# A causal linear-attention layer with a gated feed-forward on one core: prefix states summed by a scan on VectorE, both heads of a unit in one operation, the output projection moved ahead of the state product

## The chip, the cores and the metric

The kernel runs on one core of one Trainium2 chip. A core has TensorE (PE, matmuls, with weight loads shown as PEld), VectorE (DVE), ScalarE (ACT), GpSimd (POOL), and SyncE (SP), which here only issues transfers. The metric is the device time of one execution in microseconds. The profile is of one execution.

## The reference

For 16 sequences (batches) of 512 tokens with 128 features:

```
xn  = layernorm(x)
q, k, v = xn Wq^T, xn Wk^T, xn Wv^T          # 16 heads of 64
q, k scaled by 1 / (largest norm over the tokens of the head)
num = cumsum(v) + einsum(q, cumsum(k v^T))   # causal, over the tokens
den = (1 .. n)  + einsum(q, cumsum(k))
s   = (num / den) Wo^T + bo
g   = silu(FFN(xn))                          # hidden 384, gated with silu
out = x + s * g
```

## The kernel before, in words

Every product is made of three matmuls: both operands are split into a part "hi" (rounded to 16 bits) and a rest "lo", and hi·hi, hi·lo and lo·hi are added in PSUM.

**Batches and units.** The outer loop runs over 16 batches, the inner one over t = 0 to 7, the pairs of heads. One turn is a unit, u = 8b + t; there are 128. The tokens of a batch lie in four chunks of 128. In unit u the queries and keys of the *next* unit n = u + 1 are projected, and the attention of unit u is computed:

- `scores`: k^T q within each chunk, for both heads, into the two banks of `b_s` (L620).
- `make_weights`, `copy_weights`, `split_weights`, once for each head h: VectorE adds a constant and masks (`weights`, L1065), ScalarE rounds to `w_hi` (L870), GpSimd subtracts (`w_lo`, L426). GpSimd's `invert_norms(n)` (the power -1/2, L419) stands between its two `split_weights`.
- `norms`, `reduce_norms`, `spread_norms`, `norms_of_heads`, `invert_norms`: the largest norms of q and k of unit n. VectorE's `reduce_norms` (L1082, L1084) stands between the weights of head 0 and of head 1.
- `states`: for chunks j = 0 to 2, k^T v of chunk j (`k_tok` comes by a transposing DMA). The moving operand is repeated 3 - j times, so that it is added to the state of every later chunk: 198, 132 and 66 columns (L603), six matmuls of each. ScalarE copies the sum from PSUM to `state_hi` (L876), VectorE subtracts (`state_lo`, L1104).
- `sums_before` (L629) writes the cumulated values into the banks of the scores; `attend_before` (L640) adds q times the states of the chunks before; `attend_own` (L647, once for each head) adds weights times values. Then `normalise` divides on VectorE (L1075, L1077).
- `project_out(u - 2)` (L543 to L545 into `b_y`) projects the outputs of two units earlier, turned by DMA. It stands between the two `attend_own`.
- In between stand the values of later units (`values`, `b_x`), a piece of the feed-forward in `b_n` (a `ffn_gate` or `ffn_up` in t = 0 to 5, none in t = 6, all of `ffn_down` in t = 7), `turn_mixed` in t = 2, `sum_xn` in t = 3 and `sum_values` in t = 5 and 6. The last three stand between `attend_before` and `attend_own`.

**What sets the order.** The program of each engine is written out by hand, one list for each engine, with counting semaphores between them. Each engine executes its list in order, so that an instruction that waits holds everything behind it. The banks of `b_s` serve both scores and outputs: the scores of unit u + 1 wait for `normalise(u)`. Before the loop stands a head (loads, scales of the weights, the first projections and the values of half 0), behind it a tail.

## Time and profile before

| | |
|---|---|
| median of 3 runs | 1084.15 us (1083.97 to 1090.87) |
| the profiled execution | 1084.34 us, span 1082.6 us |
| PE busy | 1003.6 us, 93% |
| VectorE, ScalarE, GpSimd busy | 75%, 68%, 60% |
| mean granted clock of TensorE | 0.986 |

The time of the execution is 1.7 us more than its span. Busy time is an average over the whole program; what a wait costs has to be read where it stands in a unit, which the chain of waits shows: for every moment the instruction, or the wait, on which the end depended.

### The profile page before, as it was taken

The numbers are of one execution on the slowest core, as the hardware profiler recorded it, in microseconds if no ns is written. First come the engines' busy times: TensorE is split into PE (matmuls) and PEld (weight loads), VectorE is DVE, ScalarE is ACT, GpSimd is POOL, SyncE is SP. The second block draws the span as 40 slices with busy tenths as digits, with TensorE's granted clock in tenths as the row PEclk, the third lists the DMA queues.
The fourth block names the chain that finished last, engine by engine and source line by source line (L and its number), as shares of the span: only waits on it lengthen the run. The fifth ranks groups of instructions, "written<-read, shape, count | busy, mean of one in ns | idle before, by whom it ended". The sixth has DMA issues, their size and how long they took to land.

```text
span 1082.6 us, 38185 instructions
## 1 busy us (share of the span) xinstructions
PE 1003.6 (93%) x15050; PEld 587.4 (54%) x15050; DVE 810.4 (75%) x1816; ACT 739.4 (68%) x1345; POOL 645.8 (60%) x664
## 2 busy tenths in 40 slices
PE   5689999999999999999999999999999999999995
PEld 2345555555555555555555555555556555555553
DVE  6877777877777777787777778777777777777763
ACT  4566766776777766767766767667777677677662
POOL 4555656665665665665655656655656556566564
PEclk8989999999999999999999999999999999999998
DMA  4122343524334242332424234262433434243332
GB/s 133 29 60 60 63 92 57 106 53 97 65 63 95 58 96 59 71 88 62 96 58 99 58 69 93 57 100 58 79 81 63 92 58 97 60 73 78 60 81 56
DMA packets 289906, 80.45 MB, mean 74 GB/s; under 512 B 263104, under 2 KB 289344, under 8 KB 289728
## 3 DMA queue, kind: packets, MB, share of 16 engines
q1 hardware_dynamic: 289728, 78.00, 35.9%
q8 instruction: 121, 1.98, 0.8%
q14 instruction: 57, 0.47, 0.2%
HBM read 11.08 MB, written 4.19 MB: 14 GB/s over the span
## 4 chain that ended last, share of the span: by engine, by line
PE 72%; DVE 10%; issue 9%; DMA 3%; POOL 3%; SPq 2%; ACT 1%; POOLq 0%; ACTq 0%; DVEq 0%
PE b_s L647 8%; PE b_s L620 7%; PE b_t L603 6%; PE b_n L587 5%; PE b_s L640 5%; PE b_n L593 3%; PE b_n L543 3%; PE b_n L544 3%; PE b_n L545 3%; PE b_s L629 3%; PE b_y L543 2%; PE b_y L544 2%; PE b_y L545 2%; PE b_x L543 2%; DVE weights L1065 2%
## 5 line engine op out<-in xcount | busy, mean ns | idle before, releaser
L426 POOL TENSOR_TENSOR w_lo<-weights,w_hi 128x512 f16<-128x512 f32 x256 | 296.7, 1159 | 398.5 <-ACT w_hi L870 398.4
L1065 DVE SCALAR_TENSOR_TENSOR weights<-b_s,causal 128x512 f32<-128x512 f32 x256 | 176.7, 690 | 74.4 <-PE b_s L620 72.4
L870 ACT ACTIVATE w_hi<-weights 128x512 f16<-128x512 f32 x256 | 161.2, 630 | 64.0 <-DVE weights L1065 63.5
L839 ACT ACTIVATE q_sq<-b_q 128x512 f32<-128x512 f32 x128 | 76.4, 597 | 157.3 <-PE b_q L545 157.3
L1094 DVE SCALAR_TENSOR_TENSOR q_lo<-b_q,norm_inv,q_hi 128x512 f16<-128x512 f32 x128 | 96.1, 751 | 85.5 <-ACT q_hi L851 85.5
L432 POOL TENSOR_TENSOR o_lo<-o,o_hi 128x512 f16<-128x512 f32 x128 | 148.3, 1159 | 1.8 <-ACT o_hi L883 1.8
L851 ACT ACTIVATE q_hi<-b_q,norm_inv 128x512 f16<-128x512 f32 x128 | 87.9, 687 | 48.5 <-POOL norm_inv L419 48.3
L647 PE MATMUL b_s<-v_hi,w_hi 128*128 128x66 f16 x1024 | 120.0, 194 | 0.1
L647 PE MATMUL b_s<-v_lo,w_hi 128*128 128x66 f16 x1024 | 119.2, 193 | 0.0
L647 PE MATMUL b_s<-v_hi,w_lo 128*128 128x66 f16 x1024 | 118.4, 193 | 0.0
L647 PEld LDWEIGHTS b_s<-v_hi,w_hi 128*128 128x128 f16 x1024 | 93.7, 97 | 31.4 <-issue 12.8
L603 PE MATMUL b_t<-v_hi,k_tok 128*64 128x198 f16 (+2 forms) x1536 | 91.7, 225 | 12.1 <-issue 9.8
L647 PEld LDWEIGHTS b_s<-v_lo,w_hi 128*128 128x128 f16 x1024 | 94.6, 97 | 15.0
L620 PE MATMUL b_s<-q_hi,k_hi 64*128 64x128 f16 x1024 | 94.3, 219 | 8.8 <-DVE o L1077 8.8
L1099 DVE SCALAR_TENSOR_TENSOR k_lo<-b_k,norm_inv,k_hi 128x512 f16<-128x512 f32 x128 | 95.0, 742 | 0.0
L647 PEld LDWEIGHTS b_s<-v_hi,w_lo 128*128 128x128 f16 x1024 | 94.8, 97 | 0.0
L587 PE MATMUL b_n<-q_sq,head_sum 128*32 128x256 f32 x512 | 81.0, 388 | 14.3 <-ACT q_sq L839 1.3
L620 PE MATMUL b_s<-q_hi,k_lo 64*128 64x128 f16 x1024 | 93.2, 217 | 0.0
L620 PE MATMUL b_s<-q_lo,k_hi 64*128 64x128 f16 x1024 | 93.2, 217 | 0.0
L419 POOL TENSOR_TENSOR norm_inv<-norm_sq,minus_half 128x2 f32<-128x2 f32 x128 | 89.1, 696 | 5.4 <-DVE norm_sq L1089 5.4
L1077 DVE TENSOR_TENSOR o<-b_s,rden 128x512 f32<-128x512 f32 x128 | 88.5, 691 | 4.4
L1055 DVE SCALAR_TENSOR_TENSOR v_lo<-b_x,v_hi 128x512 f16<-128x512 f32 x125 | 86.4, 691 | 5.8 <-ACT v_hi L863 0.2
(218 smaller groups left out, 2870.5 us busy)
## 6 DMA issues: line engine op xcount, KB each, us to landing
x_in<-X SPq DMA_DIRECT2D x16, 256.0 KB, 4.2
x_res<-X SPq DMA_DIRECT2D x16, 256.0 KB, 4.3
out<-out_sb SPq DMA_DIRECT2D x16, 256.0 KB, 3.0
k_tok<-k_hi SPq DMA_TRANSPOSE x128, 2.3
k_tok<-k_lo SPq DMA_TRANSPOSE x128, 2.4
oT_hi<-o_hi SPq DMA_TRANSPOSE x128, 2.5
oT_lo<-o_lo SPq DMA_TRANSPOSE x128, 2.4
wv<-WvT SPq DMA_DIRECT2D x1, 512.0 KB, 4.1
```

Source lines behind the costliest of these rows:

```text
L419: pool.tensor_tensor(norm_inv[:, :], norm_sq[:, :], minus_half[:, 0:2], ALU.pow)\
L426: pool.tensor_tensor(w_lo[:, h], weights[:, h], w_hi[:, h], ALU.subtract).then_inc(w_lo_ready[h], 1)
L432: pool.tensor_tensor(o_lo[:, u % 2], o[:, u % 2], o_hi[:, u % 2], ALU.subtract)\
L587: mm = pe.matmul(norms_ps_view[32 * g:32 * g + 32], head_sum[:, :], sq[:, (g % 2) * (N // 2):(g % 2 + 1) * (N // 2)], start=True, stop=True)
L603: mm = pe.matmul(st_ps[h * DH:(h + 1) * DH, j:3], k_tok[:, k_part, j, h * DH:(h + 1) * DH], moving.to_broadcast([P, 3 - j, VE]), start=(j ...
L620: mm = pe.matmul(b_s_both[:, h, cols], k_part[rows, cols], q_part[rows, u % 2, cols], start=(p == 0), stop=(p == 2), skip_group_check=True)
L647: mm = pe.matmul(o_bank(h)[:, c], w_part[:, h, c], v_part[:, half, c, 2 * pair + h, :], start=False, stop=(c == C - 1 and p == 2), skip_gr ...
L870: act.activation(w_hi[:, h], weights[:, h], ACT.Copy).then_inc(w_hi_ready[h], 1)
L1065: dve.scalar_tensor_tensor(out=weights[:, h], in0=b_s_both[:, h].rearrange("p (c q) -> p c q", c=C), scalar=W_SCALE, in1=causal_all, op0=A ...
L1077: dve.tensor_tensor(o[:, u % 2].rearrange("p c h e -> p h c e"), o_banks[:, :, :, 0:DH], rden[:, :, :, :].to_broadcast([P, 2, C, DH]), ALU ...
L1094: dve.scalar_tensor_tensor(out=q_lo[:, n % 2], in0=b_q[:, :], scalar=norm_inv[:, 0:1], in1=q_hi[:, n % 2], op0=ALU.mult, op1=ALU.subtract) ...
L1099: dve.scalar_tensor_tensor(out=k_lo[:, :], in0=b_k[:, :], scalar=norm_inv[:, 1:2], in1=k_hi[:, :], op0=ALU.mult, op1=ALU.subtract).then_in ...
```

## The change

Per unit:

- The matmuls of `states` no longer repeat their moving operand: each chunk's product goes to its own place, with the three chunks interleaved column by column, 18 matmuls of 66 columns. A scan on VectorE (`sum_states`) then forms the running sums over the chunks: state = state * carry + new, where carry is 0 at each first chunk. It reads PSUM and `carry`, and writes `state_sums` in SBUF. `state_hi` and `state_lo` are formed from there.
- `weights`, `w_hi` and `w_lo` are each made for both heads in one instruction of 1024 elements in place of two of 512. On VectorE `reduce_norms` now stands behind it, on GpSimd `invert_norms` stands ahead of it.
- `project_out(u - 2)` moves from between the two `attend_own` to ahead of `attend_before`.

In the head and in unit 0: the scale of the columns of Wo (`scale_of_columns`) and its two predecessors on GpSimd and ScalarE move from unit 0 into the head, `ln_statistics(1)` and `ln_moments(1)` move behind the weights and states of unit 0, and the second half of the scale of Wv and two groups of values change places with projections and norms. At the end, the last unit's outputs are turned by TensorE and split from PSUM, where two transposing DMAs did it.

On VectorE, unit t = 3 of batch 1, from `normalise` of the unit before (`rden`, `o`) to the rest of the keys (`k_lo`). `b_n` is the bank of the norms, `norm_cols` and `norm_sq` lead to `invert_norms`. Before:

```order
L1075 RECIPROCAL rden<-b_s 128x8
L1077 TENSOR_TENSOR o<-b_s,rden 128x2x4x64
L1065 SCALAR_TENSOR_TENSOR weights<-b_s,causal 128x512
L1082 TENSOR_REDUCE b_n<-b_n 128x1
L1084 TENSOR_TENSOR norm_cols<-b_n,norm_pick 128x4
L1065 SCALAR_TENSOR_TENSOR weights<-b_s,causal 128x512
L1089 TENSOR_REDUCE norm_sq<-b_n 128x2
L1055 SCALAR_TENSOR_TENSOR v_lo<-b_x,v_hi 128x8x64
L1104 TENSOR_TENSOR state_lo<-b_t,state_hi 128x198
L1094 SCALAR_TENSOR_TENSOR q_lo<-b_q,norm_inv,q_hi 128x512
L1099 SCALAR_TENSOR_TENSOR k_lo<-b_k,norm_inv,k_hi 128x512
```

Now:

```order
L1103 RECIPROCAL rden<-b_s 128x8
L1105 TENSOR_TENSOR o<-b_s,rden 128x2x4x64
L1092 SCALAR_TENSOR_TENSOR weights<-b_s,causal 128x1024
L1110 TENSOR_REDUCE b_n<-b_n 128x1
L1112 TENSOR_TENSOR norm_cols<-b_n,norm_pick 128x4
L1117 TENSOR_REDUCE norm_sq<-b_n 128x2
L1082 SCALAR_TENSOR_TENSOR v_lo<-b_x,v_hi 128x8x64
L1134 SCALAR_TENSOR_TENSOR state_sums<-carry,b_t 128x198
L1139 TENSOR_TENSOR state_lo<-state_sums,state_hi 128x198
L1122 SCALAR_TENSOR_TENSOR q_lo<-b_q,norm_inv,q_hi 128x512
L1127 SCALAR_TENSOR_TENSOR k_lo<-b_k,norm_inv,k_hi 128x512
```

The second `weights` has gone from between `norm_cols` and `norm_sq`, the first is of 1024 elements and ahead of the reduction; `state_sums` is new behind `v_lo`, and `state_lo` takes both operands from SBUF.

On GpSimd, around the turn from t = 0 to t = 1 of batch 1 (`gate_up` is the scale of the feed-forward's gate). Before:

```order
L426 TENSOR_TENSOR w_lo<-weights,w_hi 128x512
L419 TENSOR_TENSOR norm_inv<-norm_sq,minus_half 128x2
L426 TENSOR_TENSOR w_lo<-weights,w_hi 128x512
L432 TENSOR_TENSOR o_lo<-o,o_hi 128x512
L452 TENSOR_TENSOR gate_up<-gate,out_up 128x512
L426 TENSOR_TENSOR w_lo<-weights,w_hi 128x512
L419 TENSOR_TENSOR norm_inv<-norm_sq,minus_half 128x2
L426 TENSOR_TENSOR w_lo<-weights,w_hi 128x512
```

Now:

```order
L426 TENSOR_TENSOR norm_inv<-norm_sq,minus_half 128x2
L433 TENSOR_TENSOR w_lo<-weights,w_hi 128x1024
L440 TENSOR_TENSOR o_lo<-o,o_hi 128x512
L460 TENSOR_TENSOR gate_up<-gate,out_up 128x512
L426 TENSOR_TENSOR norm_inv<-norm_sq,minus_half 128x2
L433 TENSOR_TENSOR w_lo<-weights,w_hi 128x1024
L440 TENSOR_TENSOR o_lo<-o,o_hi 128x512
L453 TENSOR_TENSOR xs_lo<-xn,xs_hi 128x512
```

`norm_inv` no longer stands between two `w_lo`, but ahead of the one `w_lo` of 1024 elements.

The diff, cut to what matters:

```diff
@@ -186,7 +188,9 @@
         norms_ps_view = b_n[:, 0:N // 2]
         spread_ps = b_n[:, 256:260]
         norm_max_ps = b_n[:, 262:263]
-        st_ps = b_t[:, 0:3 * VE].rearrange("p (c e) -> p c e", c=3)
+        col_sums = b_t[:, 384:512]
+        st_ps = b_t[:, 0:3 * VE].rearrange("p (e c) -> p c e", c=3)
+        state_sums_view = state_sums[:, :].rearrange("p (e c) -> p c e", c=3)
 
         wv_in = sem("wv_in")
         wq_in = sem("wq_in")
...
@@ -419,11 +426,12 @@
                 pool.tensor_tensor(norm_inv[:, :], norm_sq[:, :], minus_half[:, 0:2], ALU.pow)\
                     .then_inc(norm_inv_ready, 1)
 
-            def split_weights(u, h):
-                pool.wait_ge(w_hi_ready[h], u + 1)
+            def split_weights(u):
+                pool.wait_ge(w_hi_ready, u + 1)
                 if some(2 * u):
                     pool.wait_ge(o_ps, 2 * u)
-                pool.tensor_tensor(w_lo[:, h], weights[:, h], w_hi[:, h], ALU.subtract).then_inc(w_lo_ready[h], 1)
+                pool.tensor_tensor(w_lo[:, :, :, :], weights[:, :, :, :], w_hi[:, :, :, :], ALU.subtract)\
+                    .then_inc(w_lo_ready, 1)
 
             def outputs_lo(u):
                 pool.wait_ge(o_hi_ready, u + 1)
@@ -474,6 +482,9 @@
             pool.memset(ones_r[:, :].bitcast(F32), 1.0).then_inc(pool_const, 1)
             pool.memset(v_hi[:, :, :, :, DH:VE], 1.0).then_inc(v_filled, 1)
             pool.memset(v_lo[:, :, :, :, DH:VE], 0.0).then_inc(v_filled, 1)
+            carry_view = carry[:, :].rearrange("p (e c) -> p e c", c=3)
+            pool.memset(carry_view[:, :, 0:1], 0.0).then_inc(carry_filled, 1)
+            pool.memset(carry_view[:, :, 1:3], 1.0).then_inc(carry_filled, 1)
             pool.memset(vs[:, :, :, :], 0.0).then_inc(rows_filled, 1)
             pool.memset(chunk_rows[:, :, :], 0.0).then_inc(rows_filled, 1)
             pool.memset(chunk_count[:, :], 0.0).then_inc(rows_filled, 1)
...
@@ -599,11 +613,8 @@
                 for j in range(3):
                     for p, (k_part, v_part) in enumerate(((0, v_hi), (0, v_lo), (1, v_hi))):
                         for h in range(2):
-                            moving = v_part[:, half, j, 2 * pair + h, :].rearrange("p (o e) -> p o e", o=1)
-                            mm = pe.matmul(st_ps[h * DH:(h + 1) * DH, j:3],
-                                           k_tok[:, k_part, j, h * DH:(h + 1) * DH],
-                                           moving.to_broadcast([P, 3 - j, VE]),
-                                           start=(j == 0 and p == 0), stop=(j == 2 and p == 2),
+                            mm = pe.matmul(st_ps[h * DH:(h + 1) * DH, j], k_tok[:, k_part, j, h * DH:(h + 1) * DH],
+                                           v_part[:, half, j, 2 * pair + h, :], start=(p == 0), stop=(p == 2),
                                            skip_group_check=True)
                 mm.then_inc(state_ps, 1)
 
...
-            qk_weights(1)
             project_qk(0)
+            spread_scale(1)
             sum_xn(0)
+            v_weights(1)
+            values(0, 0, 0, first_banks[0])
             norms(0)
+            pe.wait_ge(scale_step, 1)
+            values(0, 0, 1, first_banks[1])
             spread_norms(0)
-            v_weights(1)
-            pe.wait_ge(scale_step, 1)
+            pe.wait_ge(xc_lo_ready, 1)
+            scale_of_columns()
             pe.wait_ge(wv_scaled, 2)
-            for c in range(C):
+            for c in range(2, C):
                 values(0, 0, c, first_banks[c])
+            pe.wait_ge(col_step, 1)
             sum_values(0, 0)
             pe.wait_ge(rows_ready, 3)
-
-            def scale_of_columns():
-                pe.wait_ge(wo_sq_ready, 1)
-                for t in range(NP):
-                    mm = pe.matmul(b_y[:, 0:P], ones_b[:, :], wo_sq[:, t, :], start=(t == 0), stop=(t == NP - 1),
-                                   skip_group_check=True)
-                mm.then_inc(col_sq_ps, 1)
 
             def body(b, first, last):
...
@@ -805,6 +827,11 @@
                     if t == 7:
                         ffn_down(b)
 
+                    if first and t == 2:
+                        pe.wait_ge(wo_hi_ready, 1)
+                        pe.wait_ge(wo_lo_ready, 1)
+                    if not (first and t < 2):
+                        project_out(u - 2)
                     attend_before(u)
                     if t == 0 and first:
                         sum_values(0, 1)
@@ -816,17 +843,15 @@
                         sum_values(b + 1, t - 5)
 
                     attend_own(u, 0, half, pair)
-                    if first and t == 0:
-                        scale_of_columns()
-                    if first and t == 2:
-                        pe.wait_ge(wo_hi_ready, 1)
-                        pe.wait_ge(wo_lo_ready, 1)
-                    if not (first and t < 2):
-                        project_out(u - 2)
                     attend_own(u, 1, half, pair)
 
             batches(body)
             project_out(NB * NP - 2)
+            pe.wait_ge(o_ready, NB * NP)
+            for c in range(C):
+                mm = pe.transpose(b_q[:, c * P:(c + 1) * P],
+                                  o[:, (NB * NP - 1) % 2, c].rearrange("p h e -> p (h e)"), ident[:, :])
+            mm.then_inc(oT_ps_last, 1)
             project_out(NB * NP - 1)
...
                     act.wait_ge(o_ps, 2 * u)
-                act.activation(w_hi[:, h], weights[:, h], ACT.Copy).then_inc(w_hi_ready[h], 1)
+                act.activation(w_hi[:, :, :, :], weights[:, :, :, :], ACT.Copy).then_inc(w_hi_ready, 1)
 
             def copy_state(u):
-                act.wait_ge(state_ps, u + 1)
+                act.wait_ge(state_sums_ready, u + 1)
                 if some(u):
                     act.wait_ge(o_ps, 2 * u)
-                act.activation(state_hi[:, :, :], st_ps, ACT.Copy).then_inc(state_hi_ready, 1)
+                act.activation(state_hi[:, :, :], state_sums_view, ACT.Copy).then_inc(state_hi_ready, 1)
 
             def copy_outputs(u):
                 act.wait_ge(o_ready, u + 1)
...
                         copy_values(0, t - 4, NP * b + 5 + t, 16 * b + 8, b_x[:, :])
-                    copy_weights(u, 1)
                     copy_state(u)
                     if more:
                         scale_q(n)
                         scale_k(n)
                     if first and t == 0:
                         copy_sums(0, 1)
-                        act.wait_ge(wo_scaled, 1)
-                        act.activation(wo_sq[:, :, :], wo_s[:, :, :], ACT.Square).then_inc(wo_sq_ready, 1)
                     if t == 1 and not last:
                         copy_rows(b + 1)
                     if first and t == 1:
...
@@ -1056,13 +1083,14 @@
                                          scalar=V_BACK, in1=v_hi[:, half, c, :, 0:DH], op0=ALU.mult,
                                          op1=ALU.subtract).then_inc(v_lo_ready, 1)
 
-            causal_all = causal[:, :].rearrange("p (o q) -> p o q", o=1).to_broadcast([P, C, P])
-
-            def make_weights(u, h):
-                dve.wait_ge(scores_ps, 2 * u + h + 1)
+            causal_all = causal[:, :].rearrange("p (o q) -> p o q", o=1).to_broadcast([P, 2 * C, P])
+
+            def make_weights(u):
+                dve.wait_ge(scores_ps, 2 * u + 2)
                 if some(u):
-                    dve.wait_ge(w_lo_ready[h], u)
-                dve.scalar_tensor_tensor(out=weights[:, h], in0=b_s_both[:, h].rearrange("p (c q) -> p c q", c=C),
+                    dve.wait_ge(w_lo_ready, u)
+                dve.scalar_tensor_tensor(out=weights[:, :, :, :].rearrange("p h c q -> p (h c) q"),
+                                         in0=b_s_both[:, :, :].rearrange("p h (c q) -> p (h c) q", c=C),
                                          scalar=W_SCALE, in1=causal_all, op0=ALU.add, op1=ALU.mult)\
                     .then_inc(weights_ready, 1)
 
@@ -1099,9 +1127,16 @@
                 dve.scalar_tensor_tensor(out=k_lo[:, :], in0=b_k[:, :], scalar=norm_inv[:, 1:2], in1=k_hi[:, :],
                                          op0=ALU.mult, op1=ALU.subtract).then_inc(k_lo_ready, 1)
 
+            def sum_states(u):
+                dve.wait_ge(state_ps, u + 1)
+                if some(u):
+                    dve.wait_ge(state_hi_ready, u)
+                dve.tensor_tensor_scan(state_sums[:, :], carry[:, :], b_t[:, 0:3 * VE], 0.0, ALU.mult, ALU.add)\
+                    .then_inc(state_sums_ready, 1)
+
             def split_state(u):
                 dve.wait_ge(state_hi_ready, u + 1)
-                dve.tensor_tensor(state_lo[:, :, :], st_ps, state_hi[:, :, :], ALU.subtract).then_inc(state_lo_ready, 1)
+                dve.tensor_tensor(state_lo[:, :, :], state_sums_view, state_hi[:, :, :], ALU.subtract).then_inc(state_lo_ready, 1)
 
             def mix(b):
                 dve.wait_ge(y_part, (b + 1) * NP)
...
@@ -1255,9 +1293,6 @@
                         normalise(u - 1)
                     if t in (2, 4, 6):
                         multiply_up(b, t // 2 - 1)
-                    if t == 0 and first:
-                        ln_statistics(1)
-                        ln_moments(1)
                     if t == (1 if first else 0) and not last:
                         ln_apply(b + 1)
                     if t == 2 and not first:
@@ -1265,22 +1300,24 @@
                     if t == 5 and b + 2 < NB:
                         ln_statistics(b + 2)
                         ln_moments(b + 2)
-                    make_weights(u, 0)
+                    make_weights(u)
                     if more:
                         reduce_norms(n)
-                    make_weights(u, 1)
                     if more:
                         norms_of_heads(n)
                     if t < 4:
                         split_values(1, t, NP * b + 5 + t, b_x[:, :])
                     elif not last:
                         split_values(0, t - 4, NP * b + 5 + t, b_x[:, :])
+                    sum_states(u)
                     split_state(u)
                     if more:
                         split_q(n)
                         split_k(n)
                     if first and t == 0:
                         split_sums(0, 1)
+                        ln_statistics(1)
+                        ln_moments(1)
                     if first and t == 1:
                         scale_columns()
                         weights_lo(wq_p, wq, 0, halves[1], wq_hi_ready, wq_lo_ready, 2)
@@ -1294,6 +1331,10 @@
 
             batches(body)
             normalise(NB * NP - 1)
+            dve.wait_ge(oT_hi_last, 1)
+            last_turned = (NB * NP - 1) % 2
+            dve.tensor_tensor(oT_lo[:, last_turned], b_q[:, :].rearrange("p (c q) -> p c q", c=C),
+                              oT_hi[:, last_turned], ALU.subtract).then_inc(oT_lo_last, 1)
             mix(NB - 1)
             add_residual(NB - 1)
 
```

## Rows read from the trace of the kernel before

**Rows 1.** The page, busy time: engine, us busy (share of the span) xinstructions.

```profile
PE 1003.6 (93%) x15050; PEld 587.4 (54%) x15050; DVE 810.4 (75%) x1816; ACT 739.4 (68%) x1345; POOL 645.8 (60%) x664
```

**Rows 2.** The chain of waits, two batches 14 apart: start us, us, engine tile line.

```profile
108.62 0.78 PE b_s L620 x24
...
1010.28 0.78 PE b_s L620 x24
```

**Rows 3.** The chain of waits, one whole unit (t = 1 of batch 7).

```profile
503.49 0.78 PE b_s L620 x24
...
505.77 0.37 PE b_n L593 x2
...
506.14 0.64 PE b_t L603 x18
...
507.75 0.45 PE b_s L640 x18
...
508.20 0.47 PE b_s L647 x12
...
509.31 0.36 PE b_s L647 x12
...
509.68 0.22 PE b_q L543
```

**Rows 4.** The chain of waits, pieces of units t = 2, 5 and 6.

```profile
515.68 0.59 PE b_t L699 x4
...
537.00 0.38 PE b_n L593 x2
...
547.68 0.33 PE b_t L543
```

**Rows 5.** Timeline of VectorE, mid-kernel: start us, us, engine line operation, shapes [idle before].

```profile
504.30 0.69 DVE L1065 SCALAR_TENSOR_TENSOR weights<-b_s,causal 128x512 f32<-128x512 f32 x1 [1.13 <-PE b_s L620]
...
507.24 0.36 DVE L1104 TENSOR_TENSOR state_lo<-b_t,state_hi 128x198 f16<-128x198 f32 x1
...
533.50 0.69 DVE L1077 TENSOR_TENSOR o<-b_s,rden 128x512 f32<-128x512 f32 x1
...
535.72 0.69 DVE L1065 SCALAR_TENSOR_TENSOR weights<-b_s,causal 128x512 f32<-128x512 f32 x1
```

**Rows 6.** Groups by line and shape: xcount | busy us, mean ns | idle before.

```profile
L1236 DVE TENSOR_TENSOR wo_t<-wo_s,col_down 128x1024 f32<-128x1024 f32 x1 | 1.2, 1226 | 0.0
...
L987 ACT ACTIVATE wo_hi<-wo_t 128x1024 f16<-128x1024 f32 x1 | 1.1, 1056 | 2.7 <-DVE wo_t L1236 2.7
...
L502 POOL TENSOR_TENSOR wu_lo<-wu,wu_hi 128x384 f16<-128x384 f32 x1 | 0.9, 906 | 0.0
...
L863 ACT ACTIVATE v_hi<-b_x 128x512 f16<-128x512 f32 x125 | 74.3, 595 | 15.4 <-PE b_x L545 12.3
...
L1055 DVE SCALAR_TENSOR_TENSOR v_lo<-b_x,v_hi 128x512 f16<-128x512 f32 x125 | 86.4, 691 | 5.8 <-ACT v_hi L863 0.2
...
L876 ACT ACTIVATE state_hi<-b_t 128x198 f16<-128x198 f32 x128 | 41.0, 320 | 9.7 <-PE b_t L603 9.5
```

**Rows 7.** Timeline of GpSimd: two steps mid-kernel, two in the head.

```profile
506.85 0.70 POOL L419 TENSOR_TENSOR norm_inv<-norm_sq,minus_half 128x2 f32<-128x2 f32 x1
...
507.51 1.16 POOL L426 TENSOR_TENSOR w_lo<-weights,w_hi 128x512 f16<-128x512 f32 x1
...
31.65 1.89 POOL L505 TENSOR_TENSOR wo_s<-wo,scale_up 128x1024 f32<-128x1024 f32 x1
...
54.62 2.30 POOL L530 TENSOR_TENSOR wo_lo<-wo_t,wo_hi 128x1024 f16<-128x1024 f32 x1 [3.56 <-ACT wo_hi L987]
```

**Rows 8.** Timeline of VectorE in the head.

```profile
30.74 0.96 DVE L1018 TENSOR_TENSOR ln_dev<-ln_stats 128x4 f32<-128x4 f32 x1
...
31.74 1.81 DVE L1021 SCALAR_TENSOR_TENSOR ln_gap<-ln_gap 128x4 f32<-128x4 f32 x1
...
54.87 2.61 DVE L1134 SCALAR_TENSOR_TENSOR wk_lo<-wk,qk_scale,wk_hi 128x512 f16<-128x512 f32 x1
```

79 lines of the change are left out of this document (53 added, 26 removed).

## The prediction

> **What bounds the kernel now.** I read the page first. TensorE is busy 93% of the span [rows 1]. The chain of waits says what one round costs: from the scores of unit 0 of batch 1 to those of unit 0 of batch 15, 14 batches, it takes 1010.28 - 108.62 = 901.66 us, 64.40 a batch and 8.05 a unit [rows 2]. In a plain unit the chain stays on TensorE from the scores at 503.49 to the next projection at 509.68 [rows 3]: nothing else comes last there. The projections behind it are six matmuls of 0.22 (L543 to L545, 512 columns each), 1.3 us, so the round is 7.49. The reader is to see that the other engines only just come in time: GpSimd's second `w_lo` ends at 507.51 + 1.16 = 508.67 [rows 7], and the `attend_own` that needs it starts at 509.31, 0.64 later [rows 3]. Less work for TensorE pays only while this slack lasts, so I follow the new chain through the other engines.
>
> All times below are counted from the start of a unit's scores. TensorE's are from [rows 3] unless another group is named.
>
> **States on TensorE.** 18 matmuls of 66 columns take the place of 18 of 198, 132 and 66. The nearest row is L640, 18 matmuls of 66 columns in 0.45, its first hand-off included; today's is 0.64. At best 0.26 is gained (writing with a stride of three columns may take some back, at most all of it). Whether it counts depends on what follows.
>
> **Both heads' weights on VectorE.** `weights` starts at 0.81 (504.30 [rows 5]). An instruction of 1024 elements took 1.23 on VectorE against 0.69 for 512 [rows 5, 6]: +0.54. Behind it are `reduce_norms` and, on TensorE, `spread_norms`. Where VectorE set the pace before, the norms' product started 537.00 - 535.72 = 1.28 after the weights did [rows 4, 5]. It will start 1.28 + 0.54 = 1.82 after them, at 2.63. TensorE is ready for it at 505.77 - 503.49 = 2.28, so it now stands for 0.35.
>
> **The norms on to GpSimd.** `spread_norms` takes 0.37. Then come `norm_sq` on VectorE and two hand-offs, for which I take 0.28 (an estimate: a small instruction and twice the 0.05 to 0.1 that a hand-off takes). `invert_norms` starts at 3.28. It used to stand behind the first `w_lo`; now it stands ahead of the only one. From its start to the next instruction of GpSimd is 507.51 - 506.85 = 0.66 [rows 7], so `w_lo` starts at 3.94. `w_hi`, 1.06 for 1024 elements [rows 6], is there by 0.81 + 1.23 + 0.03 + 1.06 = 3.13 and does not count.
>
> **`w_lo` of 1024.** The same shape and types took 2.30 once [rows 7], the upper bound, as it may have begun with a wait. The lower comes from the slope: 384 elements 0.91 [rows 6], 512 elements 1.16 [rows 7], so 0.25 for 128, and 1.16 + 4 x 0.25 = 2.17. I take 2.17: `w_lo` ends at 6.11. Before, two of 1.16 with `norm_inv` between them ended at 5.18.
>
> **The scan and the state.** VectorE's `sum_states` stands behind `split_values`: `v_hi` follows `w_hi` (3.13 + 0.55), then `v_lo`, 0.69 [rows 6], to 4.4. The trace has no scan. The lower bound is 0.36, the same 198 elements in `state_lo` [rows 5]; the upper is 1.23, five times as many elements [rows 6]. I take 0.36. With `state_hi`, 0.32 [rows 6], `state_lo` is asked for at 5.1, or at 6.0 at the upper bound: both are while `w_lo` runs on GpSimd (3.94 to 6.11), so the scan's own length falls out of the sum.
>
> **Two operands in SBUF.** This is the step that costs most. `state_lo` used to read PSUM and SBUF; it now reads `state_sums` and `state_hi`, both in SBUF, as does no VectorE instruction that meets `w_lo` now. The head shows such instructions beside GpSimd: `ln_gap`, four elements, took 1.81, and ended at 33.55, when `wo_s` on GpSimd ended at 31.65 + 1.89 = 33.54 [rows 7, 8]. `wk_lo`, 512 elements, took 2.61 and ended at 57.48, while `wo_lo` ended at 56.92 [rows 7, 8]. They stood until GpSimd's instruction was over, then took 0.01 for 4 elements and 0.56 for 512. For 198 I interpolate 0.22: `state_lo` ends at 6.11 + 0.22 = 6.33.
> The Trainium skill has it as a rule (SBUF — State Buffer, Who interferes with whom): a VectorE instruction with two inputs in SBUF and a GpSimd instruction that reads SBUF shut each other out for the whole length of the one that started first. By that rule the time is the forecast below; with a change of operands that costs nothing it would be that of rival B.
>
> **The rest of the round.** `state_lo` to `attend_before`: 507.75 - 507.60 = 0.15 [rows 3, 5]; TensorE would be there by 3.00 + 0.45 + 0.97 (sums and feed-forward, from 506.78 to 507.75) + 0.64 (`project_out`) = 5.1, so the moved projection only fills a wait of 1.4. `attend_before` runs from 6.48 to 6.93, both `attend_own` to 7.77 (0.47 + 0.37), the projections to 9.06. There the next scores start; `k_lo` and `normalise` come before that. **The plain round grows from 7.49 to 9.06.**
>
> By unit: t = 0, 1, 4: 9.06. In t = 7 `ffn_down` (nine matmuls of 0.22 to 0.25 for three) brings TensorE to `attend_before` at about 6.5, so 9.06 too. t = 2: + 0.59 for `turn_mixed` [rows 4], behind the wait, so it counts in full: 9.65. t = 3: six short matmuls, half of an `attend_own`: 9.25. t = 5 and 6: `sum_values`, 0.33 + 2 x 0.22 = 0.77 [rows 4]: 9.83. In t = 5 the statistics of the next batch come first on VectorE, weights start 535.72 - 533.50 = 2.22 after `o` [rows 5], `o` about 0.3 behind the outputs: 7.77 + 0.3 + 2.22 = 10.29 instead of 9.06 + 0.81 = 9.87: + 0.4, so 10.2. The sum is 75.2 a batch, 10.8 more than 64.4. Times 16: +173 us.
>
> **Head and tail.** In the head VectorE no longer stands 0.96 and 1.81 in moments ahead of the first weights [rows 8], and unit 0 is rid of the column sums and of ScalarE's square ahead of them (1.06 for that size [rows 6]). Between nothing and 12 us; I take 7. The tail turns the last outputs by TensorE instead of DMA, but behind `project_out(126)`, which still waits for its DMA: 0, within 2.
>
> **Sum.** The profiled execution's own time is 1084.3 (span 1082.6 and 1.7 around it); the median of the runs, 1084.15, is the same. 1084 + 173 - 7 = **1250 us**.
>
> **The rivals.**
> - **B, the two SBUF operands cost nothing.** For it: the stalls of the head were in a few single instructions. Against it: both ended to the hundredth, or by their own length, after GpSimd did. `attend_own` then waits for `w_lo` alone, 6.16, and the plain round is 6.16 + 0.84 + 1.29 = 8.29. `attend_before` ends at 6.1 (state_lo at 5.1 + 0.36, + 0.15 + 0.45), so t = 2 to 3 and 5 to 7 give 8.8, 8.4, 9.4, 9.0 and 8.85; 69.3 a batch, + 4.9. 1084 + 78 - 7 = 1155.
> - **C, faster.** The place is `attend_own`'s wait for `w_lo`. Were `w_lo` and `state_lo` ready when TensorE arrives (5.1 for the state, 5.5 for the weights), TensorE would stay the bound and gain 0.2 to 0.26 in each of 128 units: 1084 - 33 - 7 = 1044. It decides from a `w_lo` of 1.5 us or less for 1024 elements. For it: TensorE fills 93% and its work shrinks. Against it: 2.30 and the slope of 2.0 ns an element.
> - **D, the clock.** TensorE stands about 1.7 us of 9 instead of hardly at all. If the granted clock falls to its lower level in part of the units, the 3.7 us of TensorE on the round (scores, norms, `attend_before`, `attend_own`, projections) double there: in one unit of ten, + 47, 1297.
> - **E, GpSimd goes on with `o_lo`** (1.16) before VectorE gets its turn. + 1.1 in each unit: about 1390. Against it: `ln_dev` ended at 31.70, although `wo_s` was already queued behind and started at 31.65 [rows 7, 8].
>
> **The numbers.** Forecast 0.64, B 0.16, D 0.06, E 0.06, C 0.05; 0.03 for something unforeseen. The forecast's own range is 1215 to 1285: the `w_lo` of 2.30 adds 17, a larger or absent head gain and the interpolated 0.22 the rest. To hold 8 in 10 the range has to reach to B: 1150 to 1290. Faster by over 1% (about what a measurement tells from no change) has C's 0.05 and a little of the rest, 0.06; within 1% 0.02, as no case lies there; slower 0.92.
>
> **What would show it.** In the changed kernel's trace: `w_lo` of 2.2 to 2.3 us, following `norm_inv` without a gap; `state_lo` far longer than 0.36, up to 1.4, ending 0.2 after `w_lo`; TensorE's idle time before L651 (`attend_before`), about 1.4 a unit, and before `spread_norms`, 0.35; L616's states at 0.4 to 0.45. A `state_lo` of 0.36 means B. No idle time ahead of `attend_before` or `attend_own` means C. A mean granted clock under 0.95 means D. Wrong would be, above all, a POOL instruction of 1024 elements that is not twice one of 512, or an instruction of VectorE that gets its second operand all the same.

## The result, and the profile after

| | before | changed |
|---|---|---|
| median | 1084.86 us (4 runs) | 1281.23 us (1280.04 to 1282.46, 4 runs) |
| ratio | | 1.180, 95% interval 1.176 to 1.184 |
| span of the profiled execution | 1082.6 us | 1280.0 us |
| mean granted clock | 0.986 | 0.979 |

The change makes the kernel slower by 18%, 196 us; 1250 were forecast, in a range of 1150 to 1290. The page of the changed kernel, busy time as in [rows 1], then its chain by engine and its groups by line:

```profile
PE 1019.2 (80%) x15054; PEld 582.6 (46%) x15054; DVE 933.3 (73%) x1817; ACT 723.6 (57%) x1217; POOL 642.2 (50%) x537
...
PE 34%; DVE 34%; issue 19%; ACT 11%; POOL 1%; DMA 1%; ACTq 0%; SPq 0%; DVEq 0%; POOLq 0%
...
L433 POOL TENSOR_TENSOR w_lo<-weights,w_hi 128x1024 f16<-128x1024 f32 x128 | 272.7, 2130 | 4.1 <-ACT w_hi L895 4.1
L1092 DVE SCALAR_TENSOR_TENSOR weights<-b_s,causal 128x1024 f32<-128x1024 f32 x128 | 156.7, 1224 | 86.8 <-PE b_s L631 84.8
...
L1139 DVE TENSOR_TENSOR state_lo<-state_sums,state_hi 128x198 f16<-128x198 f32 x128 | 128.0, 1000 | 69.0 <-ACT state_hi L901 69.0
...
L901 ACT ACTIVATE state_hi<-state_sums 128x198 f16<-128x198 f32 x128 | 60.1, 469 | 156.2 <-DVE state_sums L1134 156.2
```

TensorE has about the same work as before (1019 us for 1004), but fills 80% of the span, not 93%. The chain runs over VectorE as much as over TensorE. `state_lo` takes 1.00 on the mean; the same 198 elements took 0.36 [rows 5]. The profile counts an instruction that stands as busy: some 81 of the 123 us by which VectorE's busy time grew are this. GpSimd is not busier (642 us for 646), and yet its `w_lo` of 2.13 sets the round. The two waits of TensorE that this makes (engine, tile, line, who ended it: us in total, times, longest):

```profile
PE b_s L651 <- DVE state_lo L1139: 147.6, 112, 1.9
...
PE b_n L607 <- DVE norm_cols L1112: 60.1, 126, 1.2
```

The first is the wait of `attend_before` for `state_lo`, the second that of `spread_norms` for VectorE. A plain unit in the chain, to be laid beside [rows 3]:

```profile
592.11 0.82 PE b_s L631 x24
...
592.96 1.24 DVE weights L1092
...
595.18 0.59 ACT v_hi L888
...
596.40 0.57 DVE state_sums L1134
...
596.99 0.48 ACT state_hi L901
...
597.49 0.98 DVE state_lo L1139
598.47 0.14 issue
598.61 0.45 PE b_s L651 x18
599.06 0.84 PE b_s L658 x24
```

Why `state_lo` takes 0.98 stands in the timeline, first GpSimd, then VectorE:

```profile
596.10 2.13 POOL L433 TENSOR_TENSOR w_lo<-weights,w_hi 128x1024 f16<-128x1024 f32 x1
598.18 1.28 POOL L440 TENSOR_TENSOR o_lo<-o,o_hi 128x512 f16<-128x512 f32 x1
```

```profile
596.40 0.56 DVE L1134 TENSOR_TENSOR_SCAN state_sums<-carry,b_t 128x198 f32<-128x198 f32 x1
597.49 0.97 DVE L1139 TENSOR_TENSOR state_lo<-state_sums,state_hi 128x198 f16<-128x198 f32 x1 [0.53 <-ACT state_hi L901]
```

`w_lo` ends at 598.23. `state_lo` starts before and ends at 598.46, 0.23 later; in all 128 units it is 0.23 to 0.24. The scan, which reads SBUF and PSUM, runs through in 0.56 beside the same `w_lo`. GpSimd's `o_lo` is queued directly behind, and VectorE still gets in: `o_lo` takes 1.28 for the 1.16 it took as `w_lo` of the same size [rows 7].

The mean round by unit, over batches 1 to 14, from the starts of the scores in each kernel's trace (e4 and so on are the experiments below):

| | t=0 | 1 | 2 | 3 | 4 | 5 | 6 | 7 | batch |
|---|---|---|---|---|---|---|---|---|---|
| before | 7.49 | 7.56 | 7.98 | 7.96 | 7.95 | 8.49 | 8.21 | 8.77 | 64.4 |
| predicted | 9.06 | 9.06 | 9.65 | 9.25 | 9.06 | 10.2 | 9.83 | 9.06 | 75.2 |
| changed | 9.08 | 9.07 | 9.56 | 9.25 | 9.08 | 10.57 | 10.73 | 9.33 | 76.7 |
| e5 projection moved | 7.39 | 7.56 | 7.97 | 7.86 | 8.15 | 8.80 | 8.14 | 8.77 | 64.7 |
| e4 + weights merged | 8.37 | 8.37 | 8.37 | 8.37 | 8.37 | 9.28 | 8.51 | 9.32 | 69.0 |
| e1 + scan, sums in PSUM | 8.37 | 8.37 | 8.92 | 8.50 | 8.37 | 9.87 | 9.49 | 9.31 | 71.2 |
| e2 changed, short `w_lo` | 9.26 | 8.51 | 9.04 | 8.68 | 8.52 | 10.02 | 9.66 | 9.31 | 73.0 |
| e3 changed, heads apart | 8.15 | 8.22 | 8.66 | 8.42 | 8.42 | 9.67 | 9.29 | 8.76 | 69.6 |
| e6 before + scan | 8.79 | 8.79 | 9.29 | 8.96 | 8.79 | 9.91 | 10.58 | 8.80 | 73.9 |
| e7 e6, sums in PSUM, projection moved | 7.61 | 7.75 | 8.21 | 8.22 | 8.19 | 9.09 | 8.59 | 8.77 | 66.4 |

12.3 a batch over 16 batches are 196 us, the whole difference; a little more is lost before batch 1 (13.7), a little less in the last batch and the tail (12.0).

### The profile page after: what moved, and what is told of

It is laid out like the page before. It is cut to its first block, busy times and chain, and to the rows that moved or that the text cites. A ratio compares the mean times of both kernels' runs of the same rounds, so it can differ in the third digit from the quotient of the medians.

```text
span 1280.0 us, 37679 instructions
## 1 busy us (share of the span) xinstructions
PE 1019.2 (80%) x15054; PEld 582.6 (46%) x15054; DVE 933.3 (73%) x1817; ACT 723.6 (57%) x1217; POOL 642.2 (50%) x537
## 4 chain that ended last, share of the span: by engine, by line
PE 34%; DVE 34%; issue 19%; ACT 11%; POOL 1%; DMA 1%; ACTq 0%; SPq 0%; DVEq 0%; POOLq 0%
DVE weights L1092 12%; DVE state_lo L1139 9%; PE b_s L658 6%; PE b_s L631 6%; ACT v_hi L888 5%; DVE state_sums L1134 5%; PE b_s L651 4%; ACT state_hi L901 4%; DVE o L1105 2%; PE b_q L551 1%; PE b_k L551 1%; PE b_q L553 1%; PE b_k L553 1%; PE b_k L552 1%; PE b_q L552 1%
## 5 line engine op out<-in xcount | busy, mean ns | idle before, releaser
L433 POOL TENSOR_TENSOR w_lo<-weights,w_hi 128x1024 f16<-128x1024 f32 x128 | 272.7, 2130 | 4.1 <-ACT w_hi L895 4.1
L1092 DVE SCALAR_TENSOR_TENSOR weights<-b_s,causal 128x1024 f32<-128x1024 f32 x128 | 156.7, 1224 | 86.8 <-PE b_s L631 84.8
L895 ACT ACTIVATE w_hi<-weights 128x1024 f16<-128x1024 f32 x128 | 135.2, 1057 | 139.6 <-DVE weights L1092 139.6
L1139 DVE TENSOR_TENSOR state_lo<-state_sums,state_hi 128x198 f16<-128x198 f32 x128 | 128.0, 1000 | 69.0 <-ACT state_hi L901 69.0
L651 PE MATMUL b_s<-state_hi,q_hi 64*128 64x66 f16 x768 | 50.2, 192 | 147.7 <-DVE state_lo L1139 147.6
L440 POOL TENSOR_TENSOR o_lo<-o,o_hi 128x512 f16<-128x512 f32 x127 | 163.1, 1284 | 0.0
L901 ACT ACTIVATE state_hi<-state_sums 128x198 f16<-128x198 f32 x128 | 60.1, 469 | 156.2 <-DVE state_sums L1134 156.2
L651 PEld LDWEIGHTS b_s<-state_hi,q_hi 64*128 64x128 f16 x768 | 37.6, 93 | 206.5 <-issue 206.5
L607 PE MATMUL b_n<-norm_cols,head_rows 128*128 128x4 f32 x256 | 49.2, 263 | 60.1 <-DVE norm_cols L1112 60.1
L607 PEld LDWEIGHTS b_n<-norm_cols,head_rows 128*128 128x128 f32 x256 | 38.6, 189 | 123.0 <-DVE norm_cols L1112 121.2
```

What stands on the lines that cost most here:

```text
L433: pool.tensor_tensor(w_lo[:, :, :, :], weights[:, :, :, :], w_hi[:, :, :, :], ALU.subtract)\
L440: pool.tensor_tensor(o_lo[:, u % 2], o[:, u % 2], o_hi[:, u % 2], ALU.subtract)\
L651: pe.matmul(o_bank(h)[:, c], q_part[rows, u % 2, cols], s_part[rows, c - 1], start=False, stop=False, skip_group_check=True)
L895: act.activation(w_hi[:, :, :, :], weights[:, :, :, :], ACT.Copy).then_inc(w_hi_ready, 1)
L901: act.activation(state_hi[:, :, :], state_sums_view, ACT.Copy).then_inc(state_hi_ready, 1)
L1092: dve.scalar_tensor_tensor(out=weights[:, :, :, :].rearrange("p h c q -> p (h c) q"), in0=b_s_both[:, :, :].rearrange("p h (c q) -> p (h c ...
```

## The experiments

The theory: `state_lo`, with both operands in SBUF, is shut out until GpSimd's `w_lo` of 2.13 is over, and the merged operations make that `w_lo` late and long. The rivals: the merging does it alone (the wait for `w_lo` would replace that for `state_lo`), the scan does it by its own length on VectorE, or the moved projection does.

### The operands of `state_lo`

**e1** puts the scan's result into free columns of the same PSUM bank, so that `state_lo` has one operand in SBUF:

```diff
-        state_sums = sb("state_sums", [P, VE * 3])
+        state_sums = b_t[:, 3 * VE:6 * VE]
```

> The changed kernel, but the scan writes its sums to free columns of the same PSUM bank, so that state_lo has one operand in SBUF. Port theory (state_lo, with two SBUF operands, is shut out until GpSimd's w_lo is over): state_lo falls from 0.97 to about 0.36, state_hi from 0.47 to 0.32, w_lo alone sets attend_own, the plain unit goes from 9.07 to about 8.3 and the time to about 1190 us. Rival, chain theory (the scan and the single large operations are late on their own, the port only hides in them): state_lo is shorter, but the state path still comes last, plain unit 8.8 or more, time 1245 or more.

Measured: 1190.5 us, ratio 1.094 (1.0925 to 1.0962). The scan and its place in the queue stayed, and 91 us went. The row of e1 that answers to the 1000 ns above:

```profile
L1139 DVE TENSOR_TENSOR state_lo<-b_t,state_hi 128x198 f16<-128x198 f32 x128 | 46.7, 365 | 51.4 <-ACT state_hi L901 51.4
```

`state_hi` also falls back, from 469 to 336 ns. The plain round is 8.37.

**e2** takes the blocker away instead: `w_lo` is computed on 4 of its 1024 elements (the rest stays zero); the operands of `state_lo` stay in SBUF.

```diff
-                pool.tensor_tensor(w_lo[:, :, :, :], weights[:, :, :, :], w_hi[:, :, :, :], ALU.subtract)\
+                pool.tensor_tensor(w_lo[:, 0, 0, 0:4], weights[:, 0, 0, 0:4], w_hi[:, 0, 0, 0:4], ALU.subtract)\
```

> The changed kernel, but GpSimd's subtraction w_lo works on 4 elements instead of 1024 (the rest of w_lo is zero, so this part of the product is left out). state_lo keeps both operands in SBUF. Port theory: GpSimd is over before state_lo starts, so state_lo takes about 0.36 and the plain unit about 8.4, the time about 1205 us. Rival, access theory (reading fp32 from SBUF with a stride of three makes state_lo slow by itself, GpSimd has nothing to do with it): state_lo stays at 0.9 to 1.0, the plain unit at 9.0, and the time within 1% of 1281.

Measured: 1219.7 us, ratio 1.121 (1.119 to 1.124): 62 us less than the changed kernel, 15 more than expected. The trace tells both. First a `state_lo` with GpSimd idle, then one of t = 0, where another instruction of GpSimd is in its way:

```profile
553.94 0.42 DVE L1141 TENSOR_TENSOR state_lo<-state_sums,state_hi 128x198 f16<-128x198 f32 x1 [0.53 <-ACT state_hi L903]
...
563.27 1.16 DVE L1141 TENSOR_TENSOR state_lo<-state_sums,state_hi 128x198 f16<-128x198 f32 x1 [0.54 <-ACT state_hi L903]
```

```profile
563.15 1.04 POOL L461 TENSOR_TENSOR gate_up<-gate,out_up 128x512 f32<-128x512 f32 x1
```

`gate_up` ends at 564.19, `state_lo` at 564.43, 0.24 later. The round of t = 0 is 9.26 in e2 and that of t = 1 is 8.51: the 0.75 are 1.16 - 0.42. So it is not `w_lo` in particular. Alone, the instruction takes 0.42, not 0.36, and `state_hi` keeps its 0.469: reading the interleaved sums from SBUF costs 0.13 + 0.06 a round by itself. These two are what I had left out. By the table e2 is above e1 by 0.14 in a plain unit and by 0.89 in t = 0, 1.8 a batch, 29 us.

### The three parts of the change

**e3** is the changed kernel with the weights made, copied and subtracted for each head apart, as before:

```diff
+                    split_weights(u, 0)
                     ...
-                    split_weights(u)
+                    split_weights(u, 1)
```

(`make_weights` and `copy_weights` likewise.)

> The changed kernel with weights, w_hi and w_lo made for each head by itself in the order of the kernel before; scan, moved projection and head stay. Port theory: state_lo now meets the second w_lo of 1.16, which ends at 5.2 after the scores' start, so it ends at about 5.4; plain unit 8.1, time about 1160 us. If the single operations were harmless and the scan alone cost all, nothing would change: 1281. If the single operations cost all, the time would be back at 1085.

Measured: 1165.6 us, ratio 1.072 (1.069 to 1.076). Undoing the merging gives back 116 us. The lock works here too: the second `w_lo` is over at 536.48, `state_lo` at 536.72:

```profile
535.32 1.16 POOL L433 TENSOR_TENSOR w_lo<-weights,w_hi 128x512 f16<-128x512 f32 x1
...
535.95 0.77 DVE L1139 TENSOR_TENSOR state_lo<-state_sums,state_hi 128x198 f16<-128x198 f32 x1 [0.54 <-ACT state_hi L901]
```

**e4** is the kernel before with the merged operations and the moved projection, without the scan.

```diff
-                    split_weights(u, 0)
                     if not (last and t == NP - 1):
                         invert_norms(u + 1)
-                    split_weights(u, 1)
+                    split_weights(u)
```

> The kernel before with the single operations for both heads and the projection ahead of the state product, but with its own states (no scan) and head. Port theory: state_lo reads PSUM and is not shut out; attend_own waits for w_lo, which ends 6.1 after the scores' start, plain unit about 8.25, time about 1130 us. Rival (all the loss comes from the scan): 1085 or less.

Measured: 1159.0 us, ratio 1.066 (1.063 to 1.068), 29 more than expected. Merging alone is a loss: TensorE waits in nearly every unit for the norms, and in 80 for `w_lo`:

```profile
PE b_n L593 <- DVE norm_cols L1084: 62.8, 126, 3.1
PE b_s L647 <- POOL w_lo L426: 33.4, 80, 1.1
```

I had missed t = 5 (9.28) and t = 7 (9.32), and 0.1 in each round. In t = 7 TensorE's own work is the longest, and its wait for the norms comes ahead of it and counts in full: 9.32 - 8.77 = 0.55 is what `weights` grew by.

**e5** moves the projection and nothing else.

```diff
+                    if not (first and t < 2):
+                        project_out(u - 2)
                     attend_before(u)
                     ...
                     attend_own(u, 0, half, pair)
-                    if not (first and t < 2):
-                        project_out(u - 2)
```

> The kernel before with the projection ahead of attend_before, nothing else. In units t = 6 (no feed-forward there) TensorE stood 0.6 to 1.0 us before attend_before; the projection, 0.65, now lies in that wait: about -0.65 in 15 units, -10 us, 1077. In the others TensorE is the bound and nothing changes. Rival (the turned outputs come later than the projection now starts): a wait for oT takes its place, 1087 or more.

Measured: 1093.8 us, ratio 1.005 (1.003 to 1.007): the gain didn't come. The plain round did fall, from 7.49 to 7.39, and t = 6 from 8.21 to 8.14 where 0.65 was expected, but t = 5 rose from 8.49 to 8.80. (t = 4 rose from 7.95 to 8.15 by one unit alone, of 10.78, in which the granted clock fell to 0.84; the other 13 have a mean of 7.95.) The chain of a unit t = 6 up to the next scores shows it:

```profile
549.22 0.70 POOL norm_inv L419
...
549.95 0.70 ACT q_hi L851
...
550.67 0.75 DVE q_lo L1094
551.42 0.45 DVE k_lo L1099
...
552.11 0.68 DVE vs L1050
...
553.07 0.70 DVE o L1077
553.77 0.14 issue
553.91 0.85 PE b_s L620 x24
```

The split of the sums (`vs`, L1050) and the division stand in VectorE's queue one behind the other, and the scores wait for the division. The unit t = 5 before it ends the same way, with TensorE idle for 0.33:

```profile
545.81 0.23 PE L620 MATMUL b_s<-q_hi,k_hi 64*128 64x128 f16 x2 [0.33 <-DVE o L1077]
```

In t = 5 and 6 `attend_own` used to be stretched by the projection, which gave VectorE the time for `vs`; with the projection moved, TensorE is through 0.65 earlier and waits (total before: 8.8 us in 2 waits):

```profile
PE b_s L620 <- DVE o L1077: 22.3, 32, 7.7
```

**e6** is the scan alone, into SBUF, with the heads apart and the projection in its old place.

```diff
-                act.wait_ge(state_ps, u + 1)
+                act.wait_ge(state_sums_ready, u + 1)
                 ...
+                dve.tensor_tensor_scan(state_sums[:, :], carry[:, :], b_t[:, 0:3 * VE], 0.0, ALU.mult, ALU.add)\
                 ...
-                dve.tensor_tensor(state_lo[:, :, :], st_ps, state_hi[:, :, :], ALU.subtract).then_inc(state_lo_ready, 1)
+                dve.tensor_tensor(state_lo[:, :, :], state_sums_view, state_hi[:, :, :], ALU.subtract).then_inc(state_lo_ready, 1)
```

> The kernel before with the scan and the 18 short state matmuls, nothing else; state_lo reads two SBUF operands beside the second w_lo. Port theory: state_lo ends 0.23 after that w_lo, at about 5.4 after the scores' start; attend_before, then attend_own, the projection and attend_own follow: plain unit about 8.8, time about 1235 us. If less work for TensorE in the states were worth anything, or the scan were hidden, 1087 or less.

Measured: 1237.0 us, ratio 1.138 (1.135 to 1.140). The plain unit is 8.79, as expected. That the total is as expected too is in part luck: in ten units t = 6 the granted clock fell (to 0.85 over the unit; 11.1 to 11.2 us instead of 9.55), 16 us that the expectation did not have. The scan alone costs 150 us, merging (with the projection moved) 72, and all three 196. The parts don't add up, since they make the same instruction late. From e6 to e3 the main difference is the projection: 71 us less, of which these 16 are the clock, as no t = 6 of e3's loop falls. Worth nothing alone (e5), the move is worth some 55 where TensorE waits ahead of `attend_before`, because it then fills the wait: 0.64 of 8.79 in a unit t = 0.

**e7** is e6 with the sums in PSUM, as in e1, and the projection moved, as in e5: the cheapest form of the scan that I could make.

> The kernel before with the scan (its sums in PSUM, so one SBUF operand), the short state matmuls and the projection moved; heads apart. Port theory: nothing shuts state_lo out; state_lo ends about 4.9 after the scores' start, attend_before ends at 5.5, plain unit about 7.6 to 7.7, time about 1110 us, 50 less than with the sums in SBUF. Rival (the scan's place in VectorE's queue costs as much as the port): 1150 or more.

Measured: 1116.9 us, ratio 1.026 (1.023 to 1.028), the plain round 7.61. The scan is still a loss of 23 us against e5. TensorE gained nothing from the shorter matmuls that could pay for it. All 18 of a unit in the chain of the changed kernel:

```profile
576.76 0.64 PE b_t L616 x18
```

0.64 for 18 matmuls of 66 columns, and 0.64 for six each of 198, 132 and 66 [rows 3]. Why, the starts of the single matmuls show. The two heads of a pair start together, so the distance from pair to pair counts. The last two pairs of a unit, each of 66 columns, first in the kernel before, then in the changed one:

```profile
506.56 0.20 PE L603 MATMUL b_t<-v_lo,k_tok 128*64 128x66 f16 x2
506.58 0.20 PE L603 MATMUL b_t<-v_hi,k_tok 128*64 128x66 f16 x2
```

```profile
595.48 0.25 PE L616 MATMUL b_t<-v_lo,k_tok 128*64 128x66 f16 x2
595.54 0.25 PE L616 MATMUL b_t<-v_hi,k_tok 128*64 128x66 f16 x2
```

By the median over all units, a pair of the kernel before takes 85 ns with 198 columns, 57 with 132 and 29 with 66: it pays for what it streams. In the changed kernel, in e1 and in e6 a pair of 66 takes 57. What is left that differs between the two pairs of 66 is how they are written: side by side, or three columns apart. At 29 each the nine pairs would be through 0.25 earlier (an estimate, 9 x 0.028); no run tried the short matmuls without the interleaving.

### Mending the misses

**e8** is e5 with the statistics of the next batch behind the weights of unit 0 in the head, as the changed kernel has them:

```diff
-                    if t == 0 and first:
-                        ln_statistics(1)
-                        ln_moments(1)
                     ...
+                        ln_statistics(1)
+                        ln_moments(1)
```

> As the run with the projection alone, and the statistics of batch 1 moved behind the states of unit 0, as the change has them. VectorE no longer stands in them ahead of the first weights (4.9 us), but has them (1.7) and the wait for the reciprocal root on GpSimd before unit 1: 2 to 3 us less than the projection alone, about 1074. Rival (they come to stand on the chain where they are now): no gain or 1 to 2 us more.

Measured: 1090.2 us, ratio 1.002 (1.000 to 1.005). That is 3.6 below e5, with intervals that overlap; the 1074 had taken e5's gain for granted. The first batch is 1.5 us shorter (the scores of unit 8 start at 107.00, against 108.55 before and in e5), and t = 5 and 6 cost what they cost in e5.

**e9** is e8 with the split of the sums behind the division in VectorE's queue (one turn later, after `multiply_up`):

```diff
+                    if t in (6, 7) and not last:
+                        split_sums(b + 1, t - 6)
                     ...
-                    if t in (5, 6) and not last:
-                        split_sums(b + 1, t - 5)
```

> The kernel of e8 with the split of the sums moved behind the normaliser in VectorE's queue. If the wait of TensorE for the normalised rows in t=5 and t=6 is the price of the projection's move, these units shorten by the split's 0.3 to 0.5 us each: t=5 from 8.77 to 8.1 to 8.5, t=6 from 8.10 to 7.6 to 7.9, and the time comes to 1075 to 1080 us. Rival: the split now delays VectorE's weights of the same unit and so the next norms, and eats it: about 1087 us.

Measured: 1080.2 us, ratio 0.994 (0.992 to 0.996, 12 runs against 23). t = 5 falls from 8.75 to 8.38 and t = 6 from 8.14 to 7.74. This kernel beats the one before by 0.6%, clear of the interval. By its trace more of that lies before unit 8 (its scores start at 104.77, not 108.55) than in the batches (64.25 for 64.40). It could have been more: t = 4 is 8.34 on the mean (7.95 before, 8.20 in e8), of which one unit of 11.33, with the granted clock at 0.85, makes 0.23. The rest comes in some batches only. There TensorE stands ahead of the states; those waits that the trace can name are for the transposed keys:

```profile
  issue: 30.8, 37
  DMA k_tok<-k_lo: 10.5, 18
```

(Idle time of TensorE ahead of L603 in e9, us and times. Before, it was 20.5 in 30 and 4.9 in 8.) What makes these transfers late I did not try.

**e10** is the control: the diff of e9 in the kernel before, and nothing else.

> The kernel before with the split of the sums moved behind the normaliser, nothing else. There the projection stands between the sum and its use and already covers the chain through ScalarE and VectorE, so the edit should be worth nothing: 1085 to 1087 us. Rival: VectorE reaches the normaliser earlier in t=5 and t=6 and TensorE's next scores with it, 0.3 us in 32 units: 1076 us.

Measured: 1087.5 us, ratio 1.0006 (0.9994 to 1.0018): nothing. The split costs something only where the projection no longer covers it.

**e11** makes the same move in the changed kernel.

> The changed kernel with the split of the sums moved behind the normaliser. If the split ahead of it made the miss of +0.38 us in t=5 and t=6, these come back to 10.2 and 9.85 and the time falls by 16 x 0.76 = 12 us to 1269; if the falls of the granted clock in t=6 hang on that idle time of TensorE, they go too and it is about 1260. Rival: the wait only moves to the next one, 1281.

Measured: 1268.1 us, ratio 1.168 (1.165 to 1.171), 13 less than the changed kernel. t = 5 goes from 10.57 to 10.17 as expected, t = 6 from 10.22 only to 10.02, not 9.85; the long t = 6 (11.3 to 11.5 in the changed kernel, 11.6 here), of which the paragraph on the clock tells below, comes in four batches and not in seven. By the traces that is 5.9, 3.0 and 1.9 us; another 1.2 is an earlier start of the first scores, which the edit doesn't touch. So the total came nearer to the 1269 than its parts.

**e12** puts VectorE's copy of the column sums ahead of the four rests of the values in the head of the changed kernel:

```diff
+            dve.wait_ge(col_sq_ps, 1)
+            dve.tensor_copy(col_sq[:, :], col_sums).then_inc(col_step, 1)
             ...
-            dve.wait_ge(col_sq_ps, 1)
-            dve.tensor_copy(col_sq[:, :], col_sums).then_inc(col_step, 1)
```

> The changed kernel with the copy of the column sums ahead of the four rests of the values in VectorE's queue at the head. TensorE's wait of 4.1 us for it should go: 1277 us. Rival: another operand of the head is as late, 1281 us.

Measured: 1279.2 us, ratio 1.177 (1.174 to 1.180). The first scores start at 29.68, not 33.67, as expected; of the 4.0, 3.3 are left by unit 8. The total fell by 2.0, and by its ratio e12 can't be told from the changed kernel: in e12 the granted clock falls in eight units t = 6, one more than in the changed kernel (1.2 us), and in part in the last batch.

## Why the prediction was right, and where it missed

The direction and the mechanism were right. 1250 to 1281 is a miss of 31 us, and the traces place it: 20.6 between unit 8 and unit 120 (1073.4 for 14 batches, 14 x 75.2 = 1052.8 predicted), 9.9 before, about 1 behind.

**Two operands in SBUF: right.** `state_lo` ends 0.23 after `w_lo`, predicted 0.22; e1 and e2 show it by removing either side. The rule of the Trainium skill (SBUF — State Buffer, Who interferes with whom), that such an instruction stands until GpSimd's is over, holds here at three places: 0.23, 0.24 and 0.24 us after `w_lo` of 1024, `w_lo` of 512 and `gate_up`. Rival B, no cost, falls with e1: that is its kernel, at a round of 8.37 (8.29 was worked out for it). B's sum of 1155 was too low for the same reasons as the forecast: e1 measured 1190. Rival E falls by the `o_lo` in the timeline.

**Merged weights: right.** 1.224 against 1.23 from [rows 5, 6]. `norm_inv` starts 3.32 after the scores (595.43 - 592.11; 3.28 predicted), `w_lo` after 3.99 (3.94), and takes 2.13 (2.17). The plain round is 9.07, predicted 9.06.

**The scan: hidden in the changed kernel, but its length was wrong.** I took 0.36; it is 0.56. `state_lo` was asked for at 5.38 (5.1 predicted), still inside `w_lo`, so it cost nothing there. Its price can be worked out: beside a base of 0.16 us (0.69 and 1.224 for 512 and 1024 elements make 1.04 ns for each), `state_lo` of e1, 0.365 for 198, pays 1.05 ns an element, and the scan, 0.565, pays 2.07. The Trainium skill (DVE: opcode table, instruction layouts, handler registers and perf-mode slots, section 6) says that the built-in scan runs at half throughput, and the rows agree.

**States on TensorE: no gain, as its bound allowed.** The step gave at best 0.26, and named what might take it back, "at most all of it": the writing with a stride of three. All of it went: 0.64 before and now, as a pair of 66 columns takes 57 ns in place of 29 (under e7). The step did not enter the forecast's sum, but rival C rested on the gain alone.

**t = 5 and 6: mis-sized by 0.38 each, 12 us in all.** The step that failed is that `normalise` comes before the next scores. With `vs` ahead of the division in VectorE's queue it doesn't. The chain of the changed kernel in t = 5:

```profile
559.54 0.23 PE b_t L553
...
559.79 0.60 ACT vs L929
...
560.42 0.03 DVE vs L1077
560.45 0.68 issue
561.13 0.22 DVE rden L1103
...
561.37 0.70 DVE o L1105
562.08 0.14 issue
562.21 0.79 PE b_s L631 x22
```

From the sum on TensorE over ScalarE and VectorE to the scores, all in a line, while TensorE has long finished its projections. e11 took it out: it gave back all of the 0.38 in t = 5, but only 0.20 in t = 6. The other half of t = 6 stays open.

**t = 7: mis-sized by 0.27, 4 us.** I had brought TensorE to `attend_before` in time for `state_lo`. In the trace it is later than that, and the whole unit is TensorE's: nothing waits ahead of 580.53, `attend_before`, in the chain. The 0.55 of the longer weights stand ahead and count in full, as e4 shows.

**The clock: rival D came in part, 8 us.** In t = 6 of seven batches the granted clock falls. The table by stretch (window: us, busy us of PE, PEld, DVE, ACT, POOL, then PEclk, DMA share, GB/s):

```profile
566.00:570.00 4.00, 2.13 (x33) 0.97 (x32) 3.40 (x5) 1.62 (x3) 3.62 (x3) 1.00 0.00 0
570.00:574.00 4.00, 4.00 (x44) 2.06 (x45) 1.58 (x3) 1.96 (x4) 1.27 (x1) 0.57 0.37 82
574.00:578.00 4.00, 3.47 (x57) 2.18 (x52) 2.50 (x6) 2.41 (x4) 0.96 (x2) 1.00 0.16 37
```

TensorE was busy for 2.13 of the 4 us before, then worked at the lower level (1.2 GHz) with everything queued: the projections took 0.43 each, not 0.22, and `attend_own` 1.18, not 0.84. The unit lasts 11.45 instead of 10.22. That happens in every second batch of the changed kernel from 0 to 12, in four of e11, where the unit before is shorter, and in ten of e6. Idle time alone doesn't make it: in the batches between, TensorE is busy for the same 2.12 to 2.13 of the same 4 us, and keeps the full clock. e1, whose t = 6 is 9.49, has a mean of 0.994 and no such fall in its rounds. What decides in which batch it falls stays open.

**The head: no gain, 8 us.** I took 7 off. At unit 8 the changed kernel is 13.7 behind, where 10.8 - 7 was predicted; of this miss of 9.9, 2.3 are the units t = 5 to 7 of batch 0, told above, and 7.6 the head and the first units. Taking VectorE's moments out of the way [rows 8] did pay in unit 0, 12.72 instead of 15.29, but unit 1 lasts 16.08 instead of 14.88. And the first scores start at 33.67, not 28.29. The wait that I did not see:

```profile
PE b_t L551 <- DVE col_sq L1254: 4.1, 1, 4.1
```

The copy of the column sums had moved into the head, behind four `v_lo` (2.47 us in the chain), and TensorE's sums and its first q and k wait for it. After this wait TensorE works at the lower level for a while: five of the six matmuls of q and k take 0.43, not 0.22. e12 takes out wait and fall, 4.0 of the 5.4. The other 1.4 say nothing: in the traces of e4 to e10, whose head up to there is that of the kernel before or nearly so, the first scores start anywhere from 26.96 to 29.76.

**The tail**: 0 within 2 was predicted, 0.9 lost between the scores of unit 127 and the end.

By parts, taken from the table above in this order: moving the projection + 0.3 a batch, merging + 4.3, the scan with its sums in PSUM + 2.2, its sums in SBUF + 5.5. Times 16: 4, 69, 36 and 88 us. In another order the shares are others, as e6 shows, and the last one holds the falls of the clock (8 us) and the slower reading from SBUF (0.19 a round, e2). The trace of e5 is of a run at 1088.7, 5 below its median; by the medians the projection costs 7.

## What to carry to other kernels

Before an operand is moved from PSUM to SBUF, look who runs on GpSimd at that moment: a VectorE instruction with two SBUF operands waits for the end of GpSimd's (seen here beside `w_lo` and `gate_up`, which both read SBUF), and the longer that one has been made, the dearer it is. Merging two instructions saves their overhead once, but makes the first half as late as the second; on a ring of engines that hand a unit round, that delay is the price, and busy time doesn't show it. And a piece of TensorE's work that looks free to move may be the cover of a chain on other engines: read in each kind of unit, not only in the plain one, who comes last when it is gone.
